# The low parts of the shared expert's weights on GpSimd instead of VectorE, with every engine's order of steps rewritten

### Which function is being tuned?

```python
# attention block on layernorm(x)
z = self_attn(x, Wq1, Wk1, Wv1);            x = layer_norm(x + z, ln1_g, ln1_b)
z = cross_attn(x, context, Wq2, Wk2, Wv2);  x = layer_norm(x + z, ln2_g, ln2_b)
z = relu(x @ fc1_w + fc1_b) @ fc2_w + fc2_b
x = layer_norm(x + z, ln3_g, ln3_b)
...
# experts on layernorm(x): 16 experts, 12 tokens of each batch for each, and one shared expert on all tokens
scores = softmax(einsum('bsd,ed->bse', h, gate_w)).transpose(0, 2, 1)
topk_w, topk_idx = top_k(scores, 12)
x_tok = take_along_axis(h[:, None], topk_idx[..., None], axis=2)
g = einsum('becd,efd->becf', x_tok, Wg);  u = einsum('becd,efd->becf', x_tok, Wu)
eo = einsum('becf,edf->becd', gelu(g) * u, Wd) * topk_w[..., None]
out = zeros.at[topk_idx].add(eo)
shared = (gelu(h @ Ws_g.T) * (h @ Ws_u.T)) @ Ws_d.T
return x + out + shared
```

### What does the change do?

The function `slo`, which writes the six low pieces of the shared expert's weights, is issued by GpSimd (`g_`) and no longer by VectorE (`v_`). In GpSimd's new order `slo.0` to `slo.4` stand between the steps of the first and the second layer norm, among `x1a`, `xb` and `rs2`, and `slo.5` behind `wlD.0`. The four orders are written anew as a whole. TensorE has the same steps with other places and other PSUM banks. One place of note is the end: the two last `keep` steps stand ahead of the last expert's transposes `hET.15` and no longer between the `scat` steps. On ScalarE `whU.0` stands ahead of `lex.0` and `whD.0`, and `shi.4` and `shi.5` stand elsewhere.

```diff
 TENSOR_ORDER = """
...
-U.14@7 D.12@3 hET.14@0 D.13@5 G.15@2 U.15@6 hET.15@7 D.14@3 D.15@0 keep.8@5 scat.0@2 scat.1@6 keep.9@7 scat.2@4
-scat.3@3 scat.4@5 scat.5@0 scat.6@2 scat.7@7
+U.14@4 D.13@5 hET.14@2 G.15@0 U.15@6 keep.8@1 keep.9@4 hET.15@3 D.14@0 D.15@2 scat.0@5 scat.1@1 scat.2@6 scat.3@4
+scat.4@3 scat.5@0 scat.6@2 scat.7@5
...
 SCALAR_ORDER = """
...
-gel.2 hTc.2 hhi.2 hsh.0 hTc.3 hhi.3 hsh.1 gel.3 lex.0 hsh.2 whD.0 gel.4 hsh.3 gel.5 hsh.4 whD.1 gel.6 gel.7 whU.0
...
+uc.2 uTc.2 p2Tc.6 p2Tc.7 x2Tc.1 f1c.1 uc.3 uTc.3 x2Tc.2 hTc.0 shi.5 f1c.2 x2Tc.3 f1c.3 hhi.0 hTc.1 hhi.1 gel.0 hsh.0
+gel.1 hsh.1 hTc.2 gel.2 hhi.2 hTc.3 hhi.3 gel.3 whU.0 lex.0 whD.0 gel.4 hsh.2 gel.5 hsh.3 whG.0 hsh.4 whU.1 hsh.5
...
 VECTOR_ORDER = """
...
-slo.0 inv2.0 cnt2.3 mask2.2 slo.1 mask2.3 nm1.3 inv2.1 cnt2.4 cnt2.5 mask2.4 mask2.5 sum2.0 slo.2 nm2.0 cnt2.6 inv2.2
...
+sum1.3 mask2.2 cnt2.3 nm1.3 mask2.3 cnt2.4 mask2.4 cnt2.5 inv2.1 mask2.5 sum2.0 nm2.0 cnt2.6 cnt2.7 mask2.6 sum2.1
...
 POOL_ORDER = """
-rs0.0 rs0.1 rs0.2 rs0.3 rs1.0 x1a.0 rs1.1 x1a.1 rs1.2 x1a.2 xb.0 rs1.3 x1a.3 xb.1 xb.2 xb.3 rs2.0 x2a.0 rs2.1 x2a.1
...
+rs0.0 rs0.1 rs0.2 rs0.3 xb.0 rs1.0 x1a.0 rs1.1 x1a.1 rs1.2 x1a.2 rs1.3 slo.0 x1a.3 xb.1 slo.1 slo.2 xb.2 rs2.0 x2a.0
+slo.3 xb.3 slo.4 rs2.1 x2a.1 rs3.0 x3m.0 rs2.2 rs4.0 x2a.2 rs3.1 x3m.1 rs2.3 rs4.1 x2a.3 rs3.2 x3m.2 rs3.3 x3m.3 rs4.2
+rs4.3 wlD.0 slo.5 wlD.1 wlD.2 wlD.3 wlD.4 wlD.5 wlD.6 wlD.7 wlD.8 wlD.9 wlD.10 wlD.11 wlD.12 wlD.13 wlD.14 wlD.15
...
@@ -1040,12 +1040,6 @@
                 v_.tensor_tensor(hlo[:, :, pair_cols(j)], featA[:, :, pair_cols(j)],
                                  hhi[:, :, pair_cols(j)].bitcast(F32), ALU.subtract).then_inc(done["hlo"], 1)
 
-            def slo(c):
-                eng.wait_ge(done["shi"], c + 1)
-                cols = slice(c * F, (c + 1) * F)
-                v_.tensor_tensor(ws_lo[:, cols], wshared[:, cols], ws_hi[:, cols].bitcast(F32),
-                                 ALU.subtract).then_inc(done["slo"], 1)
-
             def hs_(n):
                 eng.wait_ge(done["gel"], n + 1)
                 eng.wait_ge(done["shU"], n + 1)
@@ -1190,7 +1184,7 @@
                       sum2=plain_sum("sum2", 2, "z2", x1, "x1a"), nm2=nm(2, rn[:, 1], rn[:, 0]),
                       sum3=plain_sum("sum3", 3, "f2", vbuf, "x2a"), nm3=nm(3, rn[:, 1], rn[:, 0]), x3=x3, st4=st4,
                       nm4=nm(4, xn, xres), hs=hs_, y=y, fin=fin, lsh=lsh_, score=score_, sc=sc, dix=dix_,
-                      const=const, sel=sel_, wcol=wcol_, wsel=wsel_, hsl=hsl, hlo=hlo_, slo=slo, top3=top3_, score3=score3_,
+                      const=const, sel=sel_, wcol=wcol_, wsel=wsel_, hsl=hsl, hlo=hlo_, top3=top3_, score3=score3_,
                       xgl0=xgl_(0), xgl1=xgl_(1), wlG=wl("G"), wlU=wl("U"), hE=hE_, hEl=hEl)
             v_.memset(warm[:], 0.0).then_inc(s_warm, 1)
             v_.memset(ones[:], 1.0)
@@ -1250,6 +1244,12 @@
                 g_.tensor_tensor(rn[:, 1, pair(j), :], rn[:, 1, pair(j), :], bcast_row(R_G3),
                                  ALU.mult).then_inc(done["x3m"], 1)
 
+            def slo(c):
+                eng.wait_ge(done["shi"], c + 1)
+                cols = slice(c * F, (c + 1) * F)
+                g_.tensor_tensor(ws_lo[:, cols], wshared[:, cols], ws_hi[:, cols].bitcast(F32),
+                                 ALU.subtract).then_inc(done["slo"], 1)
+
             def wlD(e):
 
                 eng.wait_ge(done["whD"], e + 1)
@@ -1259,7 +1259,7 @@
 
             then(g_.memset(nhalf[:], -0.5))
             do = dict(rs0=rs(0, "st0"), rs1=rs(1, "sum1"), x1a=affine("x1a", "nm1", x1, R_G1, R_B1),
-                      rs2=rs(2, "sum2"), x2a=x2a, rs3=rs(3, "sum3"), xb=xb, x3m=x3m, rs4=rs(4, "st4"), wlD=wlD)
+                      rs2=rs(2, "sum2"), x2a=x2a, rs3=rs(3, "sum3"), xb=xb, x3m=x3m, rs4=rs(4, "st4"), slo=slo, wlD=wlD)
             for name, unit in pool_order:
                 do[name](unit)
 

```

More of the change, by code:

```diff
@@ L78 @@
 TENSOR_ORDER = """
[L79 to L88, removed]
@@ L89 @@
-D.4@2 hET.5@7 G.7@6 hET.6@5 U.7@0 D.5@6 D.6@7 U.8@2 G.8@5 hET.7@6 U.9@0 D.7@7 hET.8@5 G.9@6 G.10@2 U.10@6 D.8@5
-hET.9@0 G.11@3 U.11@2 hET.10@7 G.12@6 D.9@3 U.12@2 hET.11@0 D.10@5 hET.12@7 G.13@6 D.11@2 U.13@3 G.14@0 hET.13@6
-U.14@7 D.12@3 hET.14@0 D.13@5 G.15@2 U.15@6 hET.15@7 D.14@3 D.15@0 keep.8@5 scat.0@2 scat.1@6 keep.9@7 scat.2@4
-scat.3@3 scat.4@5 scat.5@0 scat.6@2 scat.7@7
+m1.0@0 keep.0@1 keep.1@2 keep.2@3 xT.0@4 xT.1@5 gT.0@6 gT.1@7 e1.0@1 v.0@0 len1.0 xT.2@2 e1.1@3 v.1@4 len1.1 p1T.0@5
@@ new lines @@
+gT.2@6 z1.0@7 v.2@2 e1.2@1 xT.3@0 p1T.1@5 m2.0@3 len1.2 z1.1@6 x1T.0@7 gT.3@0 g2T.0@4 p1T.2@5 e1.3@3 e2.0@1 x1T.1@7
+e2.1@0 len2.0 len1.3 z1.2@6 g2T.1@4 v.3@2 len2.1 p1T.3@5 e2.2@7 z1.3@1 p2T.0@3 p2T.1@4 x1T.2@6 e2.3@2 len2.2 g2T.2@5
+u.0@0 len2.3 e2.4@3 p2T.2@6 uT.0@4 x1T.3@1 len2.4 e2.5@7 p2T.3@5 z2.0@0 p2T.4@2 len2.5 g2T.3@6 u.1@4 e2.6@3 uT.1@5
+x2T.0@1 p2T.5@2 len2.6 e2.7@7 z2.1@6 len2.7 f1.0@0 u.2@4 f2.0@5 x2T.1@1 uT.2@3 p2T.6@2 p2T.7@6 z2.2@0 f1.1@7 u.3@4
+f2.1@3 uT.3@2 keep.3@5 x2T.2@6 z2.3@1 hT.0@0 keep.4@7 f1.2@4 keep.5@5 f2.2@2 x2T.3@3 keep.6@6 f1.3@7 lg.0@0 hT.1@5
@@ new lines @@
+f2.3@4 lg.1 shG.0@1 shU.0@6 shU.1@3 shU.2@2 shU.3@7 shG.1@5 shG.2@4 hT.2@1 shG.3@6 hT.3@5 lg.2 lg.3 keep.7@3 shG.4@1
+shG.5@4 shU.4@5 scT.0@6 shU.5@3 shU.6@0 shG.6@2 bc.0@6 col.0@7 shG.7@1 ga1.0@4 bc.1@5 shU.7@6 ga0.0@3 bc.2@5 ga0.1@7
+ga1.1@2 bc.3@1 ga1.2@0 sd.0@5 sd.1@4 ga0.2@3 ga0.3@6 ga1.3@1 sd.2@2 sd.3@7 G.0@3 U.0@6 G.1@0 hET.0@1 U.1@3 D.0@6
+slot.0@0 hET.1@1 G.2@3 U.2@0 D.1@6 G.3@1 U.3@3 hET.2@0 G.4@1 D.2@6 hET.3@0 U.4@3 G.5@1 U.5@5 hET.4@6 D.3@0 G.6@3 U.6@4
+hET.5@1 D.4@5 G.7@0 hET.6@6 U.7@3 D.5@4 hET.7@1 D.6@0 U.8@5 G.8@6 D.7@3 U.9@1 hET.8@2 G.9@6 G.10@4 U.10@5 hET.9@6
@@ L93 @@
+D.8@1 G.11@2 U.11@0 G.12@4 D.9@3 hET.10@5 U.12@2 hET.11@6 G.13@0 hET.12@4 D.10@5 D.11@1 U.13@2 G.14@6 hET.13@0 D.12@3
+U.14@4 D.13@5 hET.14@2 G.15@0 U.15@6 keep.8@1 keep.9@4 hET.15@3 D.14@0 D.15@2 scat.0@5 scat.1@1 scat.2@6 scat.3@4
+scat.4@3 scat.5@0 scat.6@2 scat.7@5
 """
 SCALAR_ORDER = """
-m1c.0 xTc.0 xTc.1 gTc.0 xTc.2 gTc.1 exp1.0 p1Tc.0 vc.0 exp1.1 gTc.2 p1Tc.1 vc.1 xTc.3 m2c.0 x1Tc.0 gTc.3 g2Tc.0 x1Tc.1
-vc.2 exp1.2 p1Tc.2 exp2.0 exp1.3 g2Tc.1 p1Tc.3 vc.3 exp2.1 shi.0 p2Tc.0 x1Tc.2 p2Tc.1 g2Tc.2 shi.1 exp2.2 uc.0 exp2.3
@@ L97 @@
-uTc.0 shi.2 p2Tc.2 x1Tc.3 shi.3 p2Tc.3 g2Tc.3 exp2.4 uc.1 exp2.5 uTc.1 p2Tc.4 p2Tc.5 x2Tc.0 f1c.0 uc.2 exp2.6 exp2.7
-shi.4 uTc.2 p2Tc.6 x2Tc.1 shi.5 p2Tc.7 f1c.1 uc.3 uTc.3 x2Tc.2 f1c.2 hTc.0 x2Tc.3 f1c.3 hhi.0 hTc.1 hhi.1 gel.0 gel.1
-gel.2 hTc.2 hhi.2 hsh.0 hTc.3 hhi.3 hsh.1 gel.3 lex.0 hsh.2 whD.0 gel.4 hsh.3 gel.5 hsh.4 whD.1 gel.6 gel.7 whU.0
-xgh0.0 hsh.5 whG.0 whU.1 xgh1.0 xgh0.1 hsh.6 xgh1.1 xgh0.2 hsh.7 whG.1 xgh1.2 xgh1.3 xgh0.3 whG.2 gelE.0 whU.2 hEh.0
-whG.3 gelE.1 whU.3 eo.0 whD.2 gelE.2 whG.4 hEh.1 whU.4 whG.5 whD.3 eo.1 hEh.2 gelE.3 whU.5 whD.4 gelE.4 eo.2 hEh.3
@@ L102 @@
[L102 to L105, removed]
+m1c.0 xTc.0 xTc.1 gTc.0 gTc.1 xTc.2 vc.0 exp1.0 p1Tc.0 exp1.1 gTc.2 xTc.3 vc.1 p1Tc.1 m2c.0 x1Tc.0 exp1.2 gTc.3 g2Tc.0
@@ new lines @@
+vc.2 p1Tc.2 x1Tc.1 exp1.3 g2Tc.1 vc.3 p1Tc.3 exp2.0 exp2.1 p2Tc.0 x1Tc.2 p2Tc.1 shi.0 g2Tc.2 exp2.2 uc.0 shi.1 p2Tc.2
+exp2.3 uTc.0 p2Tc.3 exp2.4 x1Tc.3 shi.2 p2Tc.4 g2Tc.3 exp2.5 shi.3 shi.4 uc.1 uTc.1 x2Tc.0 exp2.6 p2Tc.5 f1c.0 exp2.7
+uc.2 uTc.2 p2Tc.6 p2Tc.7 x2Tc.1 f1c.1 uc.3 uTc.3 x2Tc.2 hTc.0 shi.5 f1c.2 x2Tc.3 f1c.3 hhi.0 hTc.1 hhi.1 gel.0 hsh.0
+gel.1 hsh.1 hTc.2 gel.2 hhi.2 hTc.3 hhi.3 gel.3 whU.0 lex.0 whD.0 gel.4 hsh.2 gel.5 hsh.3 whG.0 hsh.4 whU.1 hsh.5
+whG.1 gel.6 gel.7 xgh1.0 hsh.6 xgh1.1 xgh0.0 xgh0.1 hsh.7 xgh0.2 xgh1.2 xgh0.3 whD.1 xgh1.3 gelE.0 whG.2 hEh.0 gelE.1
@@ new lines @@
+whU.2 whG.3 whD.2 hEh.1 eo.0 gelE.2 whU.3 whG.4 whU.4 whD.3 gelE.3 eo.1 hEh.2 whU.5 whG.5 gelE.4 whG.6 whD.4 hEh.3
+eo.2 whU.6 whG.7 whU.7 whD.5 gelE.5 hEh.4 eo.3 gelE.6 hEh.5 whU.8 whD.6 whG.8 gelE.7 hEh.6 eo.4 whU.9 whG.9 whD.7
+hEh.7 whD.8 gelE.8 eo.5 whG.10 whU.10 whU.11 whD.9 hEh.8 gelE.9 whG.11 eo.6 gelE.10 eo.7 whG.12 hEh.9 whD.10 whG.13
+gelE.11 whU.12 whU.13 hEh.10 gelE.12 whD.11 hEh.11 eo.8 whG.14 whU.14 gelE.13 whD.12 hEh.12 eo.9 whD.13 eo.10 hEh.13
+whG.15 gelE.14 eo.11 whU.15 whD.14 whD.15 eo.12 hEh.14 gelE.15 eo.13 hEh.15 eo.14 eo.15
@@ L106 @@
 """
 VECTOR_ORDER = """
-st0.0 st0.1 nm0.0 nm0.1 st0.2 nm0.2 st0.3 cnt1.0 mask1.0 nm0.3 cnt1.1 inv1.0 mask1.1 sum1.0 inv1.1 nm1.0 const.0
-cnt1.2 sum1.1 nm1.1 mask1.2 cnt2.0 cnt1.3 inv1.2 mask2.0 cnt2.1 mask1.3 sum1.2 mask2.1 nm1.2 inv1.3 sum1.3 cnt2.2
-slo.0 inv2.0 cnt2.3 mask2.2 slo.1 mask2.3 nm1.3 inv2.1 cnt2.4 cnt2.5 mask2.4 mask2.5 sum2.0 slo.2 nm2.0 cnt2.6 inv2.2
-mask2.6 cnt2.7 sum2.1 slo.3 nm2.1 mask2.7 sum3.0 inv2.3 nm3.0 sum2.2 x3.0 st4.0 nm2.2 sum3.1 nm4.0 nm3.1 sum2.3 x3.1
-st4.1 nm2.3 sum3.2 nm4.1 hlo.0 nm3.2 hlo.1 sum3.3 x3.2 nm3.3 hs.0 st4.2 x3.3 st4.3 nm4.2 hs.1 nm4.3 slo.4 hlo.2 hsl.0
@@ L113 @@
[L113 to L117, removed]
@@ L118 @@
-hE.14 wlG.15 wlU.15 hEl.14 hE.15 hEl.15 y.2 fin.0 fin.1 y.3 fin.2 fin.3 fin.4 fin.5 fin.6 fin.7
```

(15 more changed lines are left out.)

### What did one profiled run look like?

One profiled execution on the slowest core, in us unless ns is written; L12 is line 12 of the kernel. 1 busy time (PEld: TensorE's weight loads), 2 busy tenths in 40 slices (PEclk: granted clock), 3 DMA queues, 4 the chain that ended last, 5 costly groups with the idle time before them and its releaser, 6 DMA issues.

```text
span 217.7 us, 3705 instructions
## 1 busy us (share of the span) xinstructions
PE 207.3 (95%) x1239; PEld 169.5 (78%) x1239; DVE 163.4 (75%) x407; ACT 126.6 (58%) x237; POOL 95.5 (44%) x86
## 2 busy tenths in 40 slices
PE   7899999999999988999999999999999999999891
PEld 3598887767677856789999997787788777877770
DVE  0746779998886867689897978986968698855382
ACT  2135355655636333624977724988999799897200
POOL 0330471739646678546052000147254645586200
PEclk9999999999999999999999999999999999999999
DMA  5999999500004370000006305997989996822104
GB/s 155 302 416 413 407 421 418 239 2 0 2 3 154 137 281 8 3 0 0 2 3 236 152 0 187 356 307 262 331 300 309 351 308 232 260 73 59 36 18 151
DMA packets 10195, 39.70 MB, mean 182 GB/s; under 512 B 1152, under 2 KB 4288, under 8 KB 7872
## 3 DMA queue, kind: packets, MB, share of 16 engines
q1 hardware_dynamic: 10176, 39.46, 51.1%
HBM read 37.06 MB, written 0.82 MB: 174 GB/s over the span
## 4 chain that ended last, share of the span: by engine, by line
PE 75%; DVE 10%; ACT 4%; issue 4%; DMA 3%; POOL 2%; SPq 0%; ACTq 0%; DVEq 0%
PE psum L532 14%; PE psum L534 14%; PE psum L533 14%; PE psum L458 8%; PE psum L444 6%; PE psum L669 3%; DMA xres<-in_x 3%; PE psum L621 2%; PE psum L526 2%; PE psum L645 2%; PE psum L430 2%; DVE st L910 1%; PE psum L470 1%; DVE nz L937 1%; PE psum L502 1%
## 5 line engine op out<-in xcount | busy, mean ns | idle before, releaser
L1257 POOL TENSOR_TENSOR we_lo<-we,whi 128x1024 fp32r<-128x1024 f32 x16 | 41.6, 2608 | 59.4 <-ACT whi L848 59.4
L848 ACT CAST whi<-we 128x1024 fp32r<-128x1024 f32 x48 | 49.3, 1049 | 9.7 <-PE psum L534 9.7
L1165 DVE TENSOR_TENSOR we_lo<-we,whi 128x1024 fp32r<-128x1024 f32 x32 | 40.1, 1285 | 1.4 <-ACT whi L848 1.3
L532 PE MATMUL psum<-whi,xgh 128*96 128x512 f32 x64 | 25.8, 404 | 0.0
L534 PE MATMUL psum<-whi,xgl 128*96 128x512 f32 x64 | 25.2, 394 | 0.0
L533 PE MATMUL psum<-we_lo,xgh 128*96 128x512 f32 x64 | 25.2, 393 | 0.0
L1216 POOL TENSOR_SCALAR ve<-mv 100x2 f32<-100x2 f32 x20 | 7.6, 380 | 33.1 <-DVE mv L913 33.0
L444 PE MATMUL psum<-featA,wsm 128*128 128x200 f32 x96 | 18.4, 338 | 0.7 <-ACT featA L725 0.7
L532 PE MATMUL psum<-whi,hTh 128*96 128x256 f32 x64 | 18.2, 284 | 0.0
L534 PE MATMUL psum<-whi,hTl 128*96 128x256 f32 x64 | 18.0, 281 | 0.0
L533 PE MATMUL psum<-we_lo,hTh 128*96 128x256 f32 x64 | 17.9, 280 | 0.0
(11 more groups left out here) (153 smaller groups left out, 513.0 us busy)
## 6 DMA issues: line engine op xcount, KB each, us to landing
we<-in_w_moe SPq DMA_DIRECT2D x16, 1024.0 KB, 7.4
we<-in_w_moe SPq DMA_DIRECT2D x16, 512.0 KB, 5.5
region<-in_ctx_tok SPq DMA_DIRECT2D x2, 768.0 KB, 15.4
we<-in_ctx_tok SPq DMA_DIRECT2D x2, 768.0 KB, 21.3
we<-in_w_moe SPq DMA_DIRECT2D x1, 1536.0 KB, 21.3
rn_all<-eo SPq DMA_DIRECT2D x16, 96.0 KB
region<-in_ctx_feat SPq DMA_DIRECT2D x2, 722.0 KB, 14.1
we<-in_ctx_feat SPq DMA_DIRECT2D x2, 722.0 KB, 18.8
```

The lines of the kernel that those rows point to most:

```text
L532: mm(ps, a_hi, b_hi, start=first, stop=False)
L848: nc.scalar.copy(whi[e % 2][:, cols], we[:, e % RING, cols]).then_inc(done["wh" + part], 1)
L1165: v_.tensor_tensor(we_lo[:, e % RING, cols], we[:, e % RING, cols], whi[e % 2][:, cols].bitcast(F32), ALU.subtract).then_inc(done["wl" + p ...
L1257: g_.tensor_tensor(we_lo[:, e % RING, cols], we[:, e % RING, cols], whi[e % 2][:, cols].bitcast(F32), ALU.subtract).then_inc(done["wlD"], 1)
```

### How long did it take before?

| | before |
|---|---|
| median time | 220.19 us (219.58 to 220.52, 3 runs) |
| profiled execution, its own time | 219.51 us |
| span of its records | 217.7 us |
| TensorE busy (matmul) | 207.3 us, 95% of the span |
| VectorE busy | 163.4 us, 75% |
| ScalarE busy | 126.6 us, 58% |
| GpSimd busy | 95.5 us, 44% |
| chain that ended last, by engine | TensorE 75%, VectorE 10%, ScalarE 4%, issue 4%, DMA 3%, GpSimd 2% |
| granted TensorE clock | 1.00 in all stretches |

### What was predicted before the run?

TensorE was taken to bound the kernel nearly everywhere. Waits of 0.8 us in the attention and 0.8 us at the end made 1.6 us, cut to 1.1 us for new waits: 219.1 us, 8 chances in 10 for 217.5 to 221.0 us.

### Did it help?

Change in run time: +0.53%.

The changed kernel takes 221.11 us (median of 12 runs) against 219.50 us for the kernel before (12 runs beside it). The ratio is 1.0053 with a 95% interval of 1.0027 to 1.0078, so it is about 1.2 us slower by the ratio (the medians lie 1.6 us apart). The profiled execution took 221.14 us, with a span of 219.4 us.

The account below looks back on a forecast made before the run.

Parts of the forecast that it names:

- That TensorE bounds the kernel and only its waits can be won or lost: Whole kernel: TensorE busy 207.3 of 217.7 us; no matmul is removed, so only its waits in between, 2.1 us ending on VectorE, can be won.
- That six pieces on GpSimd cost about 8 us of its idle time: Shared expert's low weight pieces: 4.2 us leaves VectorE; 1326 ns each on GpSimd, mostly fitting its 14.2 us idle; none awaited soon.
- That new waits cost 0.5 us: Across the new engine orders: new waits of a few tenths appear, so the 1.6 us gain was taken as 1.1 us.
- That the waits at the length sums and at a transpose behind a layer norm go, 0.8 us,: Cross attention's length sums (0.5 us) and a transpose behind a layer norm (0.3 us): both TensorE waits on VectorE should go.
- the 0.5 us at the first shared product: TensorE's wait at the first shared product, 0.5 us: in truth a wait for ScalarE's copy, so it stays.
- That the `keep` steps fill the wait at the last transposes, 0.8 us,: Kernel's end: two 0.45 us `keep` steps ahead of the last transposes fill a 0.8 us wait and save about as much behind.
- The way to the other side: Attention: a 1.3 us low piece delays a GpSimd norm step, or ScalarE's copies come late; TensorE waits 1 to 2 us more.

### Why was the prediction wrong?

The prediction was 219.1 us, 1.1 us faster; measured were 221.11 us, 1.2 us slower than the kernel before. It rested on a sum of 1.6 us of TensorE waits that should go, less 0.5 us for new ones.

- **That TensorE bounds the kernel and only its waits can be won or lost** held. It is 95% busy in both profiles, and the outcome is a matter of waits of 0.3 to 1.0 us.
- **That six pieces on GpSimd cost about 8 us of its idle time** held in size: 1270 ns each, 7.6 us. That this is all that they cost was the step that failed. It looked at GpSimd's queue alone and took an operation on GpSimd as free for VectorE beside it. The trace shows otherwise: VectorE's busy time rose from 163.4 to 166.8 us although 4.2 us of work had left it; the cast of the top-k indices took 1064 ns instead of 177 ns and ended with the sixth piece on GpSimd, and TensorE waited 0.70 us for the list of indices.
- **That new waits cost 0.5 us** was the term of the sum that was mis-sized. The two new waits come to 1.7 us, 0.70 us for the list of indices and 0.99 us before the first expert. The second has the same cause and does not come from the moved pieces: the new orders put the low part of expert 1's down weights (2.38 us on GpSimd) beside the sixteen comparisons on VectorE, and these ahead of the last low parts of the gathered tokens. One comparison took 2495 ns instead of 260. In the new orders with the pieces put back on VectorE one comparison still took 2462 ns.
- **The main cause of the slowdown is these two collisions.** With ScalarE's copy of expert 1's down weights made later, so that GpSimd works behind the comparisons, the comparisons took 261 ns each, the 0.99 us wait went, and the ratio to the kernel before fell from 1.0053 (1.0027 to 1.0078) to 0.9998 (0.9974 to 1.0023), with VectorE's order untouched. With the sixth piece also held back until the list of indices was done, the 0.70 us wait went too and the ratio was 0.9975 (0.9948 to 1.0001). The stretch from the first shared product to the first expert was 38.06 us before, 39.93 us after, 38.74 us with the first remedy and 37.87 us with both. The first remedy is clear of noise in the time; what the second adds is clear in the stretch alone, as the two ratios' intervals overlap. Without either collision the change took 218.99 us, about 0.5 us less than the kernel before by the ratio, half of the gain that was forecast.
- **That the waits at the length sums and at a transpose behind a layer norm go, 0.8 us,** came near in sum by luck; neither wait went. The attention part got 0.68 us shorter, but the waits at the length sums still came to 0.5 us, and a wait of 0.3 us behind a layer norm stood at 33.8 us in place of the one at 59.3 us. At the length sums the cause is probably again a moved piece, though no run tested it: the first one, on GpSimd from 48.06 to 49.32 us, stands beside two scalings on VectorE that took 1.62 us instead of 0.73, and VectorE runs on from them without a break to the count that TensorE waited for, 0.48 us. What went was, among others, the 0.5 us at the first shared product, which the prediction had put down to ScalarE and expected to stay. It was a collision too, in the kernel before: the low part of the features (`hlo`) took 1.69 us there from 92.04 us on instead of 0.57, beside a GpSimd product from 92.03 to 93.29 us. The longest `hlo` fell from 1690 to 577 ns.
- **That the `keep` steps fill the wait at the last transposes, 0.8 us,** was right in mechanism: that wait is gone. Of it, 0.29 us shows in the length of the expert part, 81.21 against 81.50 us; a new wait of 0.2 us stands ahead of the scatter, and where the other 0.3 us went was not read off.
- **The way to the other side** (a low piece stands ahead of a layer norm's step in GpSimd's queue) is not what made this change slow, though the time of 221.6 us that was given for it lies near the measured one. It did happen when the move alone was made in the old orders: GpSimd began the second layer norm's step 1.3 us after its input was ready, TensorE waited 1.1 us, and the ratio was 1.0118 (1.0074 to 1.0162).

The Trainium skill states a rule that fits the collisions (SBUF — State Buffer, Who interferes with whom): VectorE and GpSimd share one pair of SBUF ports as an exclusive lock, held for a whole instruction, and a VectorE copy, cast or `tensor_scalar` between SBUF operands, or an operation with two SBUF inputs beside a GpSimd operation that reads SBUF, can need it; whichever comes second waits in full. The trace agrees with the wait in full: the cast (1064 ns instead of 177), the comparison (2495 instead of 260) and `hlo` (1690 instead of 575) each end within 0.5 us after the end of the GpSimd operation that they stand beside. Which came second the recorded starts do not settle for the comparison: it starts at 128.22 us, the GpSimd operation at 128.26 us.

Neither half of the change is good by itself in the runs: the move alone gave 1.0118, the new orders with the pieces put back on VectorE 1.0184, the two together 1.0053. The places of the pieces in those two runs were chosen by hand, so these ratios hold for them; they also include executions at a mean granted clock of 0.989 to 0.992, and by their profiles the three stretches lost 1.4 and 2.1 us against 0.9 us for the two together.

### What carries over to other kernels?

Before work goes to an idle GpSimd, look at what VectorE runs in the same microseconds: a short VectorE step on the critical chain can be held up for the whole length of a long GpSimd operation, here 0.9 us for a step of 0.18 us. The waits view does not show this as idle time of VectorE, since the hold-up lies inside the instruction's duration and counts as busy; look for a maximum far above the median in the rows by source line, and lay the two engines' timelines beside each other. Moving the GpSimd operation by a few microseconds was then enough here (about 1 us for the sixth piece, 8.5 us for the low part of expert 1's weights), but check what it lands on: the same sixth piece moved some nine microseconds earlier held up another step, and no gain in time could be seen.

### What did the runs show of the hardware?

In three cases the time that a VectorE step was held up went by the GpSimd operation beside it and not by its own size: 0.89 us for the cast of 16 columns beside 1.29 us on GpSimd, 1.1 us for `hlo` of 400 columns beside 1.26 us, 2.24 us for one comparison of 100 columns beside 2.38 us.

Not every VectorE step was held up. The steps of the top-k search (`MAX8`, `FIND_INDEX8`, `MATCH_REPLACE8`) at 109.99 to 111.50 us in the kernel after took 0.25 to 0.27 us each and ended while GpSimd worked on. Where the sixth piece stood behind the list of indices, two steps that read PSUM beside it took 0.56 and 0.62 us, as in the kernel before (0.57 and 0.62), and the next one, with both inputs in SBUF, 0.88 us instead of 0.57.

It seems to go the other way too. With the low part of expert 1's down weights made later, that operation took 2.97 us on GpSimd from 136.63 us on, beside a 128x1024 subtraction of VectorE that had begun at 136.11 us and ran to 137.33 us; in the kernel before and after the same operation took 2.38 us. Of the six moved pieces, 7.6 us in all, the sixth cost TensorE 0.70 us of wait, and the first probably the 0.48 us at the length sums.
